# Embedding, gated linear attention and 4-bit feed-forward on eight cores: skipping out-of-range rows in the gather, a Gram-matrix variance, token-major queries, permuted model columns and scales moved within SBUF

**Trace summary.** How to read it: one execution, slowest core, us unless ns; L and a number is a source line. 1 busy time by engine, 2 the same in 40 slices (tenths; PEclk the granted TensorE clock), 3 DMA queues, 4 the chain that set the end, 5 groups by cost and what they waited for, 6 DMA issues and landing times.

```text
span 196.7 us, 3226 instructions; the slowest of 8 cores (190.6 to 196.7 us)
## 1 busy us (share of the span) xinstructions
PE 179.9 (91%) x1361; PEld 141.8 (72%) x1361; DVE 135.3 (69%) x201; ACT 87.7 (45%) x106; POOL 8.0 (4%) x18
## 2 busy tenths in 40 slices
PE   6919999999159899999999999999999999999994
PEld 3716679887024599977878878778788787787862
DVE  4302292889993799999999979869769777342113
ACT  3100257799500239487275573465455465211110
POOL 2200000001100001010010100100000000000000
PEclk9985999999957999999999999999999999999999
DMA  5999999204691005135261260070060000000003
GB/s 87 271 97 283 334 347 329 95 2 162 141 226 33 3 0 127 36 103 140 40 162 41 80 163 0 2 163 0 0 163 0 0 3 0 0 3 0 0 3 107
DMA packets 4974, 18.43 MB, mean 94 GB/s; under 512 B 704, under 2 KB 960, under 8 KB 4832
## 3 DMA queue, kind: packets, MB, share of 16 engines
q1 hardware_dynamic: 3600, 11.01, 18.3%
q0 software_dynamic: 1360, 7.21, 16.4%
HBM read 16.91 MB, written 1.31 MB: 93 GB/s over the span
## 4 chain that ended last, share of the span: by engine, by line
PE 82%; DVE 8%; DMA 5%; issue 2%; ACT 2%; DVEq 0%; ACTq 0%
PE ps L523 43%; PE ps L548 21%; PE ps L462 6%; DMA early<-table,rows 5%; PE ps L502 5%; PE ps L469 3%; PE ps L444 2%; ACT parts_sb L402 1%; PE ps L486 1%; DVE parts_sb L719 1%; DVE region L792 1%; DVE region L786 1%; DVE region L764 1%; PE ps L495 0%; DVE codes L675 0%
## 5 line engine op out<-in xcount | busy, mean ns | idle before, releaser
L523 PE MATMUL ps<-x2T,w 128*128 128x256 f16 (+1 forms) x480 | 43.6, 251 | 0.6 <-ACT x2T L347 0.5
L523 PE MATMUL ps<-x2T,early 128*128 128x256 f16 x384 | 43.2, 273 | 0.0
L523 PEld LDWEIGHTS ps<-x2T,w 128*128 128x128 f16 x480 | 38.9, 98 | 4.5 <-ACT x2T L347 0.9
L523 PEld LDWEIGHTS ps<-x2T,early 128*128 128x128 f16 x384 | 37.6, 98 | 4.4
L847 DVE SCALAR_TENSOR_TENSOR region<-region,undo,ps 128x512 f32<-128x512 f32 x16 | 11.9, 744 | 24.5 <-PE ps L523 24.5
L365 ACT ACTIVATE region<-region 128x512 f16<-128x512 f32 x16 | 10.1, 631 | 33.7 <-DVE region L847 33.7
L284 ACT ACTIVATE w<-codes 128x2048 f16<-128x2048 fp8e4 x12 | 22.8, 1903 | 0.5 <-DVE codes L675 0.5
L284 ACT ACTIVATE early<-codes 128x2048 f16<-128x2048 fp8e4 x12 | 22.7, 1896 | 0.0
L548 PE MATMUL ps<-w,region 128*128 128x256 f16 (+1 forms) x144 | 22.1, 308 | 0.0
L548 PE MATMUL ps<-early,region 128*128 128x256 f16 (+1 forms) x144 | 21.8, 308 | 0.0
L358 ACT ACTIVATE region<-ps,undo 128x512 f32<-128x512 f32 x16 | 10.9, 683 | 22.4 <-PE ps L523 22.3
(11 more groups left out here) (115 smaller groups left out, 144.2 us busy)
## 6 DMA issues: line engine op xcount, KB each, us to landing
scl<-scale_parts POOLq DMA_DIRECT2D x8, 768.0 KB, 5.7
early<-w_in SPq DMA_DIRECT2D x10, 512.0 KB, 18.1
packed_sb<-packed SPq DMA_DIRECT2D x8, 384.0 KB, 10.1
w_out_sb<-w_out SPq DMA_DIRECT2D x1, 1024.0 KB, 22.0
codes<-all_scales SPq DMA_DIRECT2D x1, 768.0 KB, 18.3
scale_parts<-parts_sb POOLq DMA_DIRECT2D x1, 768.0 KB, 4.1
early<-p_rows SPq DMA_DIRECT2D x1, 256.0 KB, 3.0
out<-h SPq DMA_DIRECT2D x1, 256.0 KB, 2.1
```

The lines of the kernel that those rows point to most:

```text
L523: last = nc.tensor.matmul(ps[:, GATE_BANK + 2 * b + m, i * TOK + first:i * TOK + first + count], w[:, ws, m, kt // 2, at:at + P], x2T[:, x ...
```

**Starting point.**

| what | value |
|---|---|
| time, median of 3 runs | 198.25 us (197.91 to 198.51) |
| profiled execution: span of the slowest core | 196.7 us (cores 190.6 to 196.7) |
| busy, TensorE | 179.9 us (91%) |
| busy, VectorE | 135.3 us (69%) |
| busy, ScalarE | 87.7 us (45%) |
| DMA | 18.43 MB, mean 94 GB/s |
| chain that ended last | TensorE 82%, VectorE 8%, DMA 5% |

**Reference program.**

```python
x = jax.random.randint(key, (16, 128), 0, 127998)            # ids; the table E is 32000 x 128
h = einsum('bse,me->bsm', E[x], P)                           # P: 512 x 128
# attention on n = layernorm(h), 16 heads of 32, chunks of 64
q, k, v, a, g = split(n @ w_in.T, 5)                         # w_in: 2560 x 512
q = q * rsqrt(mean(q * q, axis=-1) + eps)                    # by head
k = tanh(k); a = clip(sigmoid(a + 2), 0.6, 0.9995); u = k * v
prefix = cumprod(a)                                          # in each chunk
states = prefix * (state + cumsum(u / maximum(prefix, 1e-6)))
h = h + (sigmoid(g) * (q * states) + (1 - sigmoid(g)) * v) @ w_out.T
# feed-forward on n = layernorm(h)
Wg, Wu, Wd = (LUT[codes] * scales[:, :, None] for the three) # 4096 x 512, 4096 x 512, 512 x 4096, blocks of 32
h = h + (gelu(n @ Wg.T) * (n @ Wu.T)) @ Wd.T
```

**Patch.**

- Ids past the table are set to one past its last row, and the gather skips them. Both embedding tiles are first filled with the last row, loaded once, spread over the partitions by a matmul and copied by ScalarE. The ids load moves to ScalarE's DMA queue; after two pieces of w_in the weight loads wait until the gathers are issued, and run in another order.
- The first variance is e G e' / 512, with G the Gram matrix of the centred P, instead of statistics of h.
- Queries are made token-major, squared, summed by head, normed, and turned on TensorE.
- The model columns are permuted on the host in P, w_in, w_out and the down weights, and back in the output, so that the second norm writes whole rows.
- The scale pairs are loaded for each group straight from the SBUF tile in which they are made.
- Unpacking takes three wider operations instead of five, and TensorE, VectorE and ScalarE have new sequences up to the feed-forward steps.

```diff
...
-PIECES = [(0, Q), (1, Q), (0, A), (0, K), (0, V), (1, A), (1, K), (1, V), (0, G), (1, G)]
+PIECES = [(0, Q), (1, Q), (0, A), (1, A), (0, K), (0, V), (1, K), (1, V), (0, G), (1, G)]
 PIECE_OF = {piece: i for i, piece in enumerate(PIECES)}
 N_PIECES = len(PIECES)
-WC_SLOTS = 5
-FOLD_BANK, PIECE_BANK, PIECE_BANKS = 2, 4, 3
-IOTA_BANK, PT_BANK, MEAN_BANK, EMB_BANK = 6, 5, 3, 4
-RATE_BANK = SUM_BANK = WARM_BANK = 7
+WC_SLOTS = 6
...
-            sp.dma_start(ids_sb[:, :], ids).then_inc(ids_in, 16)
             sp.dma_start(flat(p_sb), p_rows).then_inc(p_in, 16)
-            for j in range(4):
-                load_w_in(j)
+            load_w_in(0)
             load_packed(0)
+            load_w_in(1)
+            sp.wait_ge(gathers_issued, 1)
+            load_w_in(2)
+            sp.dma_start(flat(scales_sb), all_scales).then_inc(scales_in, 16)
+            load_w_in(3)
             load_w_in(4)
-            sp.dma_start(flat(scales_sb), all_scales).then_inc(scales_in, 16)
+            sp.dma_start(flat(w_out_sb), w_out).then_inc(w_out_in, 16)
+            load_packed(1)
             for j in range(5, N_PIECES):
                 load_w_in(j)
-            sp.dma_start(flat(w_out_sb), w_out).then_inc(w_out_in, 16)
-            for g in range(1, GROUPS):
+            for g in range(2, GROUPS):
...
             def load_scales(g):
-                src = scale_parts[g].unsqueeze(1).broadcast_to([BLKS, REP, 2 * MATS * GW])
+                src = parts_sb[g:P:GROUPS].rearrange("p s m w -> p (s m w)").unsqueeze(1)\
+                    .broadcast_to([BLKS, REP, 2 * MATS * GW])
                 nc.gpsimd.dma_start(scl[:, g % 2].rearrange("p s m w -> p (s m w)"), src)\
                     .then_inc(scl_in[g % 2], 16)
             nc.gpsimd.memset(gmax[:, :], 0.0).then_inc(pool_zero, 1)
             pool.wait_ge(rows_ready, 1)
+            pool.wait_ge(last_copied, 1)
             for t in range(TT):
                 nc.gpsimd.indirect_dma_start(
                     out=emb[:, t, :], out_offset=None, in_=table,
                     in_offset=bass.IndirectOffsetOnAxis(ap=rows[:, t:t + 1].bitcast(U32), axis=0),
+                    bounds_check=VOCAB - 1, oob_is_err=False,
                 ).then_inc(emb_in[t], 16)
+            nc.gpsimd.memset(issued[:, :], 0.0).then_inc(gathers_issued, 1)
             pool.wait_ge(pool_zero, 1)
...
-            nc.gpsimd.dma_start(scale_parts.rearrange("g b w -> (g b) w"),
-                                parts_sb.rearrange("p s m w -> p (s m w)")).then_inc(parts_stored, 16)
-            pool.wait_ge(parts_stored, 16)
             load_scales(0)
             load_scales(1)
...
+            def root_first(t):
+                act.wait_ge(first_var, t + 1)
+                nc.scalar.activation(rstd[:, 0, t:t + 1], var[:, t:t + 1], ACT.Sqrt, bias=bias[:, 1:2])\
+                    .then_inc(first_std, 1)
+            def square_q(t):
+                act.wait_ge(piece_made, t + 1)
+                nc.scalar.activation(q_sq[:, t, :], ps[:, bank_of(t), :], ACT.Square).then_inc(q_squared, 1)
+            def root_q(t):
+                act.wait_ge(q_summed, t + 1)
+                nc.scalar.activation(q_sum[:, t, :], q_sum[:, t, :], ACT.Sqrt, bias=bias[:, 2:3],
+                                     scale=1.0 / HEAD_DIM).then_inc(q_rooted, 1)
...
+            act.dma_start(ids_sb[:, :], ids).then_inc(ids_in, 16)
+            act.dma_start(last_row[:, :], table[VOCAB - 1:VOCAB, :]).then_inc(last_in, 16)
+            act.wait_ge(ones_ready, 1)
             nc.scalar.activation(warm[:, 0:1], bias[:, 0:1], ACT.Sqrt)
+            act.wait_ge(last_spread, 1)
+            nc.scalar.activation(emb, ps[:, LAST_BANK, 0:P].unsqueeze(1).broadcast_to([P, TT, P]), ACT.Copy)\
+                .then_inc(last_copied, 1)
             act.wait_ge(p_turned, 1)
             nc.scalar.activation(pt_sb, ps[:, PT_BANK, :], ACT.Copy).then_inc(pt_copied, 1)
+            act.wait_ge(gram_made, 1)
+            nc.scalar.activation(gram[:, :], ps[:, GRAM_BANK, 0:P], ACT.Copy).then_inc(gram_copied, 1)
+            copy_emb(0)
             copy_wc(0)
-            copy_emb(0)
-            first_std(0)
+            copy_emb(1)
+            root_first(0)
+            root_first(1)
             copy_wc(1)
-            copy_emb(1)
             copy_embs(0)
-            first_std(1)
+            copy_embs(1)
+            convert(0, 0)
             copy_wc(2)
-            copy_embs(1)
+            square_q(0)
+            convert(0, 1)
+            root_q(0)
+            square_q(1)
             copy_wc(3)
...
             act.wait_ge(s_up_ready, 1)
             act.wait_ge(scales_in, 16)
             for m in range(MATS):
                 nc.scalar.activation(parts_sb[:, 0, m, :], scales_sb[:, m, :], ACT.Copy, scale=s_up[:, m:m + 1])\
                     .then_inc(scales_scaled, 1)
+            root_q(1)
+            copy_wc(4)
+            nc.scalar.activation(warm[:, 1:2], bias[:, 0:1], ACT.Sigmoid)
+            decay(0)
+            copy_wc(5)
+            decay(1)
+            convert(0, 2)
+            copy_wc(6)
...
-            def make_h(t):
+            def make_z(t):
+                if t == 0:
+                    pe.wait_ge(gram_copied, 1)
                 pe.wait_ge(emb_copied, t + 1)
...
+                nc.tensor.matmul(ps[:, EMB_BANK + t, P:2 * P], emb_t[:, tile_tokens(t)], gram[:, :],
+                                 start=True, stop=True).then_inc(z_made, 1)
...
+            def make_q(t):
+                if t == 0:
+                    pe.wait_ge(wc_copied, UNITS)
+                pe.wait_ge(embs_copied, t + 1)
+                nc.tensor.matmul(ps[:, bank_of(t), :], embs_t[:, tile_tokens(t)], flat(wc[:, 0:UNITS, :]),
+                                 start=True, stop=True).then_inc(piece_made, 1)
...
+            def turn_q(t):
+                pe.wait_ge(q_normed, t + 1)
+                for ct in range(CT):
+                    at = (ct % UC) * TOK + t * P
+                    last = nc.tensor.transpose(ps[:, Q_BANK + ct // UC, at:at + P], qn[:, t, ct * P:(ct + 1) * P],
                                                ident[:, :])
...
+                last.then_inc(q_turned, 1)
+            def open_sum(t):
+                pe.wait_ge(q_used, t + 1)
+                nc.tensor.matmul(ps[:, t, :], emb_t[:, tile_tokens(t)], pt_sb, start=True, stop=False)
...
+            pe.wait_ge(last_in, 16)
+            nc.tensor.matmul(ps[:, LAST_BANK, 0:P], ones[0:1, :], last_row[:, :], start=True, stop=True)\
+                .then_inc(last_spread, 1)
+            keep_warm(WARM_SECOND)
...
+            for kt in range(KT):
+                last = nc.tensor.matmul(ps[:, GRAM_BANK, 0:P], pc[:, kt, :], pc[:, kt, :],
+                                        start=(kt == 0), stop=(kt == KT - 1))
+            last.then_inc(gram_made, 1)
             fold(0)
             turn_emb(0)
+            turn_emb(1)
+            make_z(0)
+            make_z(1)
+            fold(1)
+            turn_embs(0)
+            turn_embs(1)
+            fold(2)
+            make_q(0)
+            fold(3)
+            make_q(1)
+            fold(4)
+            make_piece(2)
             pe.wait_ge(pt_copied, 1)
...
-            pe.wait_ge(q_copied, 1)
+            turn_q(0)
             make_piece(3)
             fold(5)
-            turn_rates(0)
-            pe.wait_ge(q_copied, 2)
+            pe.wait_ge(q_normed, 1)
             make_piece(4)
             fold(6)
-            turn_rates(1)
-            pe.wait_ge(a_sig, 1)
+            pe.wait_ge(q_normed, 2)
             make_piece(5)
             fold(7)
+            pe.wait_ge(a_sig, 1)
+            make_piece(6)
+            turn_q(1)
...
+            def words_of(g):
+                s = g % PACKED_SLOTS
+                return packed_sb[:, s::PACKED_SLOTS - s, :].bitcast(U32)
+            def shift_low(g):
+                dve.wait_ge(packed_in[g % PACKED_SLOTS], 16 * (g // PACKED_SLOTS + 1))
+                at["low", g] = own.mark(V_.tensor_scalar(
+                    packed_sb[:, PACKED_SLOTS, :].bitcast(U32), packed_sb[:, g % PACKED_SLOTS, :].bitcast(U32),
+                    4, 0xF0F0F0F0, ALU.logical_shift_left, ALU.bitwise_and))
+            def magnitudes(g):
                 if g >= 2:
                     dve.wait_ge(val_made, MATS * (g - 1))
+                own.wait(at["low", g])
+                at["magnitude", g] = own.mark(V_.tensor_scalar(
+                    codes[:, g % 2].bitcast(U32), words_of(g), 2, 0x1C1C1C1C, ALU.logical_shift_right,
+                    ALU.bitwise_and))
+            def join_signs(g):
+                own.wait(at["magnitude", g])
+                both = codes[:, g % 2].bitcast(U32)
+                V_.scalar_tensor_tensor(both, words_of(g), 0x80808080, both, ALU.bitwise_and, ALU.bitwise_or)\
+                    .then_inc(codes_ready, 1)
...
+            def first_variance(t):
+                dve.wait_ge(z_made, t + 1)
```

(158 more changed lines are left out.)

217 lines of the change are left out of this document (69 added, 148 removed).

**Predicted.** It carried over the feed-forward part's 129 us, fed by TensorE without a break, and let only the 68 us ahead move: gather 4.5, VectorE's waits 5.5, projection 1, together 11 us, so 187 us, range 181 to 193.

**Effect.** New time over old: 0.943, so faster.

The time fell from 198.38 us (median of 4 runs) to 187.52 us (median of 4 runs, three of them at 186.93 to 187.57 us): ratio 0.943, 95% interval 0.939 to 0.947. The span of the slowest core went from 196.7 to 184.4 us, and the cores lie within 182.1 to 184.4 us instead of 190.6 to 196.7 us. In some runs, one of these four and every run of the two old kernels with idle matmuls added (216 to 220 us) among them, two to six cores showed a granted clock of 0.83 to 0.86 throughout and a span more than 20 us longer; spans and times further down leave them out.

What follows compares the result with a forecast made beforehand.

Steps and rivals of the forecast that it cites:

- The feed-forward part is carried over, 129 us: Feed-forward part, from 67.99 us to the span's end: matmuls, conversions and scalings untouched, so its 129 us stay.
- The gather becomes about 5 us shorter and 0.5 us goes back to the wait for the last row: Gather opening the chain, 9.59 us: some 5 us less, about 0.5 us back for the last row, 4.5 us gained.
- While the gather is under way the transfer rate falls to 97 GB/s, against 271 GB/s before it: Transfers during the gather: 97 GB/s, against 271 before and 283 to 347 after, so the weight loads stall with it.
- It is short because three of four rows are skipped: Gather: three of four ids clamp to the last row; fetching only the others gives most of the 4.5 us.
- VectorE waits some 10 us out of 36 up to the projection, and half of that comes back by the Gram variance, the token-major queries and the earlier scale parts: From 20 us to the projection at 56.26 us: VectorE has about 26 us of work; 5.5 us of waits recovered.
- The Gram variance is part of that gain: First norm, ahead of the projection: named with token-major queries and earlier scale parts for 5.5 us together, no separate size.
- The projection gains 1 us by the clock: Projection, 9.45 us for 16 matmuls at a granted clock of 0.71 in its first stretch: may gain 1 us.
- The slower way, scale loads out of SBUF outlasting a group: Scale loads outlast a group's 16 us by 2 us in six groups: 12 us back, about 199 us; slower 0.07.

Runs made afterwards that it cites:

- the one with both tiles first: Kernel before, with the first norm of both embedding tiles taken together ahead of the second fold, same gather, no Gram matrix: 200.9 us, ratio 1.009.

**Why the forecast of 187 us held, and which of its steps did not.**

The main cause: the attention part, from the gather to the projection, starts and runs earlier, so that the feed-forward part begins 14.1 us sooner (53.18 instead of 67.27 us on the slowest core). The span of the slowest core fell by 12.3 us, as 1.8 us are lost behind that point. The 12.3 us split in two. With only the new gather front, held weight loads and idle matmuls ahead of the projection put into the old kernel, the slowest core fell from 196.7 to 191.3 us (two of its eight cores, at a granted clock of 0.86, left out): 5.4 us from a gather that lands early on every core and from a projection at full clock. Full clock behind the gather is not in these 5.4 us: the first fold (the multiplication of a piece of w_in with P) still took 3.38 us on that core, and three cores on which it took 1.74 us ended 2.2 to 2.4 us earlier. The other 6.9 us come with the rest of the change: 5.9 us up to the first piece of the queries, 3.1 us from there to the projection, less 2.1 us given back behind the projection's start. How the new sequences, the token-major queries and the other parts divide them was not tried, except that the Gram variance is worth nothing.

- *The feed-forward part is carried over, 129 us.* From its first matmul this part took 129.4 us before and 131.2 us after, 1.8 us more. ScalarE's 1.91 us conversion stood in the chain ahead of the second tile's copy. With that conversion moved behind the copy alone the part took 130.0 us, and the kernel 184.7 to 185.2 us instead of 186.9 to 187.6 us. The other 0.6 us go with 0.53 us for which TensorE idles for the second tile's normed rows, behind 48 matmuls instead of 72; no run tested that.
- *The gather becomes about 5 us shorter and 0.5 us goes back to the wait for the last row.* Both terms were undersized. On the slowest core the gather shrank by 6.4 us, from 9.6 us (the first of the two) to 3.2 us (the median of the two), but it was issued 2.7 us later, at 6.49 instead of 3.80 us, behind the copy of the last row. It landed 3.7 us earlier, and of that 1.6 us reached the chain, since TensorE was at its first fold until 11.8 us (13.4 us before).
- *While the gather is under way the transfer rate falls to 97 GB/s, against 271 GB/s before it.* Misread: the slice with 271 GB/s, 4.9 to 9.8 us, lies inside the gather, 3.8 to 13.4 us. On that core the rate was 229 GB/s from 3.80 to 9.84 us and 101 GB/s from there to the landing, at a DMA share of 0.89 and 1.06; only the second part was slow.
- *It is short because three of four rows are skipped.* Wrong for the kernel after. With all 256 rows fetched there the time was 187.02 us. Without the wait that holds the weight loads the gather took 6.5 to 7.5 us although it skipped the rows, against 2.5 to 3.9 us: what shortens it is that little is queued ahead of it. The repeated row did cost the old kernel: with distinct rows it took 195.37 us, 3 us less. It slowed four of the eight cores, whose gathers took 10.3 to 11.4 us, and not the others, with 7.3 to 7.7 us.
- *VectorE waits some 10 us out of 36 up to the projection, and half of that comes back by the Gram variance, the token-major queries and the earlier scale parts.* This step failed. From 20 us to the projection VectorE waited 8.8 us (36.3 us less 27.5 us busy). From the first piece to the projection it idled 5.7 us before and 5.5 us after. What came back lay ahead of that, 8.4 us of idle time becoming 1.7 us, in a stretch where VectorE waited for TensorE: from the first embedding transpose to the first piece 12.24 us became 4.84 us, with TensorE busy for 10.95 and 4.49 us at a granted clock of 0.73 and 1.00. About 1.7 of these 7.4 us are a fold that the new order puts behind the first piece.
- *The Gram variance is part of that gain.* No: without it, by statistics of h, the kernel took 186.0, 186.1 and 188.1 us, against 186.9 to 187.6 us. The first piece of the queries came about half a microsecond later, and TensorE waited less for w_in behind it (1.3 instead of 2.2 us, mean of the cores).
- *The projection gains 1 us by the clock.* The mechanism held, the size was too small. From its start to the first feed-forward matmul 11.0 us became 9.1 us, at a granted clock of 0.79 and 1.00; with TensorE kept busy in the old kernel 16 projection matmuls took 7.13 us instead of 9.45 us. Together with the first gap, the wait for the gather, the half clock cost the old kernel 4.0 us on one core whose gather lands late (192.2 against 196.2 us at gathers of 11.0 and 11.1 us); on another, where the idle matmuls ended before the gather landed, filling the gaps was worth 1.8 us (194.1 against 195.9 us at 11.6 and 11.4 us). Behind the wait for the gather TensorE's granted clock was 0.50, 1.2 GHz, and a fold took 3.43 us; where idle matmuls filled that wait, it took 1.74 us. The Trainium skill, "TensorE: Matmul & The Clock Gate", Part 1, has the clock fall to 1.2 GHz after an idle time and return to 2.4 GHz. The trace agrees with that.
- *The slower way, scale loads out of SBUF outlasting a group.* It did not come: such a load landed in 5.5 us (median), one out of DRAM in 5.7 us.

So the sum, 11 us forecast against 12.3 us in the spans and 10.9 us in the times, was right in part by luck, because its errors cancelled: 4.5 us were forecast up to the embeddings' arrival and 1.6 us came on the chain; 5.5 us were forecast from there to the projection and 10.6 us came (42.9 against 32.3 us); 1 us was forecast for the projection and 1.9 us came; and 1.8 us were lost where none was forecast.

**What to carry to other kernels.**

Read idle time by stretch and ask which engine is busy in it: an engine's waits summed over a long stretch say little about what a new order gives back. A small transfer that opens the chain belongs ahead of the large loads in time, not beside them; here holding the loads brought the first piece 5.4 us sooner and made the stretch behind it 3.2 us longer, as the weights came later, so that about 1 us of the time was left. The hold also puts the small transfer's issue into the chain of the large loads; whether issuing it sooner brings them sooner was not tried. When a stretch gets shorter, look at what the chain then goes through (here the weights, then a conversion put one place too early), since further work saved ahead of that, like the Gram variance, was worth nothing here.

**What the runs showed of the hardware.**

- A gather of 256 rows, three quarters of them one row, on all eight cores, took 7.3 to 11.4 us by core in the old kernel. In three profiled runs (the old kernel, the one with both tiles first, the one with TensorE kept busy) one core of each pair 0 and 1, 2 and 3, 4 and 5, 6 and 7 took 10.3 to 11.8 us and its neighbour 6.9 to 8.1 us; in the first of them a packet took 1.0 to 1.3 us of DMA engine time on the slow cores and 0.13 to 0.22 us on the others. With distinct rows no core took longer than 8.2 us, at 0.22 us for a packet on core 0. So the repeated row cost only one core of each pair. That the two of a pair collide on it is inferred from this; no run had fewer cores. Behind held loads, fetching it made the gathers 0.1 to 2.4 us longer, core by core, and the kernel no slower.
- A gather waits in line with loads of other queues: 2.5 to 3.9 us with the loads held and the gather issued at 6.5 us, 5.5 to 6.3 us with them held and the gather issued at 4.4 to 4.6 us, sooner behind the same first loads, 6.5 to 7.5 us with nothing held. In the last case the software queue's own packets took only 2.9% of the engines, so the gather mostly waited; in what order the engines served the queues no run shows. The Trainium skill, "DMA: Bandwidth & Descriptors", Queues, rings and completion order, says that each DMA engine takes turns between the queues it has work for, a packet at a time.
